# Whole-array products instead of pairs of 64-column tiles in two windowed attention blocks

## The diff under test

The value products of both blocks, and the projection and the MLP output of the first block, are issued as one product over all tokens of a tile: 128 columns of the array instead of two products of 64 columns each. In the last block the value product takes the padded 2 x 64 columns. `halves` is gone. The projection and the MLP output of the last block keep their form (98 columns). What is computed and what waits for what stay the same.

```diff
-        def halves(tokens, t):
-
-            if FULL:
-                return [(slice(SLOT * img, SLOT * (img + 1)), tokens[:, t, img, :]) for img in range(2)]
-            return [(slice(0, TOKENS), tokens[:, t, :, :].rearrange("p i n -> p (i n)"))]
-
...
             for t in range(shape.tiles(j)):
-                for img in range(2):
-                    last = pe.matmul(v_ps[SLOT * img:SLOT * (img + 1), t, :, :, :].rearrange(
-                        "p e s d -> p (e s d)"), xn1_t[:, t, img, :], wqkv[:, 2 * C:], start=True, stop=True)
+                last = pe.matmul(v_ps[:, t, :, :, :].rearrange("p e s d -> p (e s d)"),
+                                 xn1_t[:, t, :, :].rearrange("p i n -> p (i n)"), wqkv[:, 2 * C:],
+                                 start=True, stop=True)
             last.then_inc(v_done, 1)
...
             for t in range(shape.tiles(j)):
-                for rows, tokens in halves(att_t, t):
-                    last = pe.matmul(proj_ps[rows, t, :], tokens, wproj[:, :], start=True, stop=True)
+                tokens = att_t[:, t, :, :].rearrange("p i n -> p (i n)")
+                last = pe.matmul(proj_ps[0:TOKENS, t, :], tokens, wproj[:, :], start=True, stop=True)
             last.then_inc(proj_done, 1)
...
                 for t in range(shape.tiles(j)):
-                    for rows, tokens in halves(hid_t[:, i], t):
-                        last = pe.matmul(mlp_ps[rows, t, :], tokens, w2[:, i, :], start=(i == t == 0),
-                                         stop=(i == CHUNKS_OF_HIDDEN - 1), skip_group_check=True)
+                    tokens = hid_t[:, i, t, :, :].rearrange("p i n -> p (i n)")
+                    last = pe.matmul(mlp_ps[0:TOKENS, t, :], tokens, w2[:, i, :], start=(i == t == 0),
+                                     stop=(i == CHUNKS_OF_HIDDEN - 1), skip_group_check=True)
             last.then_inc(mlp_done, 1)
```

## What the kernel has to compute

```python
qkv = layernorm(window(roll(x))) @ qkv_w + qkv_b
attn = softmax(q @ k.T * scale + bias + mask)      # per head, N x N
out = (attn @ v).reshape(N, 96) @ proj_w + proj_b
x1 = x + roll_back(window_merge(out))
h = gelu(layernorm(x1) @ w1 + b1)                  # 96 -> 384
y = x1 + (h @ w2 + b2)                             # 384 -> 96
```

## Where the time went without the edit

| | before |
|---|---|
| time, median of 3 runs | 474.87 us (472.95 to 496.62) |
| span of the profiled execution, slowest core | 470.6 us |
| spans of the 8 cores | 468.6 to 470.6 us |
| PE (TensorE matmul) busy | 445.8 us, 95% |
| PEld (TensorE weight load) busy | 315.7 us, 67% |
| DVE / ACT / POOL busy | 355.3 / 311.1 / 286.6 us |
| chain that ended last, by engine | PE 73%, DVE 11%, POOL 5%, SPq 4% |
| granted TensorE clock | 0.993 to 1.000 of full speed |

### One profiled run, no edit

The page is one execution under the profiler, slowest core; times in us unless marked ns, Lnnn a source line. Parts: engine busy times, 40 slices in busy tenths (PEclk is TensorE's granted clock), DMA queues, the critical chain, the costliest instruction groups (busy, mean ns, idle before and its releaser), DMA issues.

```text
span 470.6 us, 15721 instructions; the slowest of 8 cores (468.6 to 470.6 us)
## 1 busy us (share of the span) xinstructions
PE 445.8 (95%) x6459; PEld 315.7 (67%) x6459; DVE 355.3 (75%) x1254; ACT 311.1 (66%) x540; POOL 286.6 (61%) x413
## 2 busy tenths in 40 slices
PE   6789999999999999899999988999999999999996
PEld 4366777676777676554253456888777888877874
DVE  7878777977788976423736999888888888888762
ACT  1367778787768777563352457777777777777771
POOL 5568688855657442145095469777777777766331
PEclk9999999999999999999999999999999999999999
DMA  6414700000000000044061000000000000000000
GB/s 132 144 14 108 163 8 1 3 2 3 1 3 3 1 3 1 2 102 114 10 170 39 1 3 1 16 15 16 14 15 16 14 16 15 16 14 17 14 14 26
DMA packets 15322, 14.93 MB, mean 32 GB/s; under 512 B 10160, under 2 KB 14036, under 8 KB 14932
## 3 DMA queue, kind: packets, MB, share of 16 engines
q1 hardware_dynamic: 11884, 11.08, 9.4%
q0 software_dynamic: 1536, 2.50, 2.1%
q10 hardware_dynamic: 1832, 0.37, 0.5%
HBM read 6.38 MB, written 2.41 MB: 19 GB/s over the span
## 4 chain that ended last, share of the span: by engine, by line
PE 73%; DVE 11%; POOL 5%; SPq 4%; issue 3%; DMA 2%; ACT 2%; POOLq 0%; ACTq 0%; DVEq 0%
PE bank L570 14%; PE bank L580 11%; PE bank L523 7%; PE bank L513 6%; PE bank L426 6%; PE bank L500 5%; PE bank L544 4%; PE bank L488 4%; PE bank L478 4%; SPq L1496 4%; PE bank L471 4%; PE bank L1597 3%; PE bank L535 2%; DMA first_x_all<-x 2%; POOL last_rstd L779 1%
## 5 line engine op out<-in xcount | busy, mean ns | idle before, releaser
L787 POOL TENSOR_TENSOR first_prob<-first_prob,first_row_max 128x512 f32<-128x512 f32 (+1 forms) x39 | 38.6, 992 | 36.6 <-DVE first_row_max L941 36.3
L787 POOL TENSOR_TENSOR last_prob<-last_prob,last_row_max 128x392 f32<-128x392 f32 x48 | 40.6, 850 | 22.3 <-DVE last_row_max L941 22.3
L779 POOL TENSOR_TENSOR last_rstd<-last_moments,minus_half 98x8 f32<-98x8 f32 (+1 forms) x19 | 27.7, 1456 | 36.9 <-DVE last_moments L887 36.9
L779 POOL TENSOR_TENSOR first_rstd<-first_moments,minus_half 128x8 f32<-128x8 f32 (+2 forms) x17 | 22.2, 1308 | 33.8 <-DVE first_moments L887 33.8
L570 PE MATMUL bank<-last_xn_t,last_w 128*128 128x392 f32 x96 | 41.0, 516 | 1.2 <-ACT last_xn_t L680 1.2
L810 POOL TENSOR_SCALAR last_xn<-last_x_all,last_moments,last_rstd 98x96 f32<-98x96 f32 x56 | 39.8, 718 | 1.5
L1706 POOL DMA_DIRECT2D conv_down<-conv_front x48 | 23.8, 504 | 26.6 <-ACT conv_front L1217 26.3
L570 PE MATMUL bank<-first_xn_t,first_w 128*128 128x512 f32 (+1 forms) x78 | 38.7, 586 | 1.1 <-ACT first_xn_t L680 0.7
L580 PE MATMUL bank<-last_w,last_hid_t 128*98 128x96 f32 x384 | 36.9, 253 | 0.0
L580 PEld LDWEIGHTS bank<-last_w,last_hid_t 128*98 128x98 f32 x384 | 34.6, 167 | 1.8 <-issue 0.2
L680 ACT ACTIVATE last_prob_t<-bank 128x392 f32<-128x392 f32 x48 | 22.2, 503 | 19.5 <-PE bank L513 19.5
(11 more groups left out here) (227 smaller groups left out, 1161.3 us busy)
## 6 DMA issues: line engine op xcount, KB each, us to landing
conv_down<-conv_front SPq DMA_DIRECT2D x48, 50.8 KB, 2.4
conv_down<-conv_front POOLq DMA_DIRECT2D x48, 50.8 KB, 2.2
conv_w_hyper<-L_Wh SPq DMA_DIRECT2D x2, 1188.0 KB, 11.3
y<-last_y SPq DMA_DIRECT2D x16, 147.0 KB
first_x_all<-x SPq DMA_DIRECT2D x1, 1392.0 KB, 7.8
first_x_all<-x SPq DMA_DIRECT2D x1, 768.0 KB, 7.8
first_w<-L_w ACTq DMA_DIRECT2D x2, 144.0 KB
last_w<-L_w SPq DMA_DIRECT2D x2, 144.0 KB
```

Source lines behind the costliest of these rows:

```text
L779: last = pool.tensor_tensor(rstd[:, norms, 0:n], moments[:, 5, norms, 0:n], minus_half[0:TOKENS, norms, 0:n], ALU.pow)
L787: pool.tensor_tensor(logits, logits, row_max[:, s, 0:2 * n].unsqueeze(2).to_broadcast([P, 2 * n, N]), ALU.subtract).then_inc(sub_done, 1)
```

## A guess before measuring

TensorE was taken to bound both attention blocks; +7.5 us in the first and -1.4 us in the last sum to +6 us on an undisturbed 474 us, so 480 us, from 471 to 486.

## Measured

The kernel now needs 0.7% more time.

The kernel became slower by 0.7%: 477.23 us (476.56 to 477.64) against 473.91 us measured beside it, ratio 1.007 with a 95% interval of 1.0049 to 1.0091. One of the four runs of the kernel before took 496.62 us, in a slower state that some executions of any program on 8 cores fall into, and the ratio leaves it out; the other three took 472.62 to 474.87 us. The forecast was 480 us, within 471 to 486.

The account below looks back on a forecast made before the run.

Parts of the forecast that it names:

- Main cause: First block's MLP output as whole products: forecast to grow from 1.98 to 2.69 us per quad, +0.71 us.
- the load and not the stream sets the pace: Whole products on TensorE: weight loading paces records at roughly 0.88 ns a column; the opposite side had 86 ns records, near 464 us.
- The estimate of 112 ns a record: Whole products with 128 columns of weights: 112 ns for each record, against 82 ns for a pair of halves.
- halving the records would not halve the time: First block's value, MLP output and projection: 16, 48 and 16 records become 8, 24 and 8, but halves already run side by side.
- The saving at a change of tile size: First block: two returns to the whole array save 0.14 us each per quad; last block: MLP output 2.25 to 2.07 us.
- value and projection of the first block: Each forecast at 0.90 us per quad of the first block as whole products, +0.09 us twice.
- +0.61 us a quad: First block's net per quad: MLP output +0.71, value and projection +0.09 each, two tile-size returns saving 0.14 us each.
- how many quads count: First block, taken as bound by TensorE throughout: its loss per quad counted over 12.25 quads, +7.5 us.
- The last block: Value adds 0.09 us, MLP output falls from 2.25 to 2.07 us: -0.09 us a quad, -1.4 us over 16 quads.

## Looking back

### Why the direction and the cause held, and two terms were too large

- **Main cause.** The kernel became 0.7% slower (477.23 against 473.91 us) because the first block's MLP output is set by the loading of weights once it uses the whole array. A whole fp32 record with 128 columns of weights follows the one before at 111.7 ns; two 64-column records run side by side in 82.5 ns. Twelve tile-and-chunk products of two records each make 24 x 29 ns = 0.70 us per quad, 1.98 to 2.68 us in the chain of waits. With the MLP output alone put back into halves, the kernel took 473.34 us, 0.9988 of the time before.

- **That the load and not the stream sets the pace** was inferred ahead of the change from 98-column records at 86 ns and from short-stream pairs at 63 ns. Two runs showed it: streaming only 32 of 96 columns left the 24 records at 2.63 us, and loading only 98 of 128 columns took them to 2.08 us. The estimate of 112 ns a record met 111.7. The Trainium skill, "TensorE: Matmul & The Clock Gate", section "LDWEIGHTS (loading the stationary operand)", puts a load at its columns divided by 1.2, in ns, whatever the rows; an estimate by that is 107 ns for 128 columns, and the traces show 109.6 (with 32 columns streamed) to 111.7 ns between records. A load's own record lasts 192 ns and overlaps the next, so the spacing is what is compared.

- **That halving the records would not halve the time** held: the 618 records that went away were halves that had run beside each other.

- **The saving at a change of tile size** held. The forecast had 0.14 us for each return to the whole array: the transposes behind the MLP output fell from 0.59 to 0.44 us, those behind the projection from 0.57 to 0.44 us, and in the last block the unchanged MLP output from 2.25 to 2.08 us. With only the value product of the last block made whole, its quads took 11.86 instead of 11.96 us. The Trainium skill, "TensorEngine Tiling (Array Packing)", section "Key Properties", says that a change of tiling mode drains the engine and that tiles load and multiply in parallel; both agree with these rows, 0.13 to 0.17 us for the first and 82.5 ns a pair for the second.

- **Mis-sized: value and projection of the first block.** They were taken as 8 x 112 = 0.90 us each and came to 0.86 us. The first of their loads now starts under the product ahead, which has the same tile size: at value it starts at 76.00 us and the first product at 76.43 us. Together this is 0.08 us of the difference between the forecast +0.61 us a quad and the measured 14.53 - 14.01 = +0.52 us.

- **Mis-sized, and the larger miss: how many quads count.** The step "+0.61 us a quad over 12.25 quads is +7.5 us" took all of the first block as bound by PE. Only the nine steps of the pipeline from the first MLP output to the last quad are nearly so, and on the profiled core they gave +3.69 us, not 9 x 0.52 = 4.7: the first of them did not lengthen at all (14.64 to 14.53 us), as before the change it already held an idle gap of 0.40 us between two records of the MLP's first layer, the last two, mixed with waits and the short quad, grew by 0.37 and 0.22 us, and the other six by 0.45 to 0.67 us. In the first 45 us PE is busy for 35.4 us, and value and projection run while others are waited for. Behind the nine steps, from 173 us on, the remaining 3.25 MLP outputs share the time with chains through VectorE; up to the first product of the convolutions they added 0.55 us (23.73 to 24.28 us). So the first block cost about 4.2 us on this core and not 7.5.

- **The last block** was forecast at -1.4 us and gave -1.26 us. Forecast +6, measured +3.3. The profiled core's +3.4 us is the sum of +4.24 and -1.26 with two pieces that were not shown to come from the change: 1.09 us more ahead of the first MLP output, where cores differ by over 2 us, and 0.67 us less in the convolutions, where the kernel before waited on this core for a queue of transfers. That the total came so near to the sum of the two blocks is in part chance.

### What to carry to other kernels

Where a small fp32 product is streamed over few columns, compare the streamed columns with the columns of weights: with 128 of weights against 96 streamed the load set the pace here, and two half-width tiles, which ran side by side, beat one product of the whole width although they issue twice the records. Where the two come out even was not measured. Set against this what entering and leaving the tile size costs (0.13 to 0.17 us here): the MLP output's 24 pairs save 24 x 29 ns = 0.70 us as halves, but a run of 8 pairs between whole products saves 0.23 us and pays two changes, about 0.3 us, so it is better whole: the projection of the first block with the transposes behind it took 1.38 us as halves and 1.30 us whole. Halves next to halves share the change: value and MLP output of the first block took 2.79 us with both as halves, and 2.99 us with value whole. The kernel that these rows favour, halves for those two products alone, was not run. And multiply a gain or loss per step only by the steps in which that engine is hardly ever idle; here the first block lost as much as 8 of its 12.25 quads would.

### What the runs showed of the hardware that had not been expected

In the run that streamed only 32 columns, the granted clock fell for a stretch in the middle of uninterrupted matmuls. Stretches of that kernel on core 3, a quad each (us, PE busy, granted clock, DMA):

```profile
77.45:93.64 16.19, 16.19 (x175) 0.89 0.00 1
93.64:108.15 14.51, 14.51 (x175) 1.00 0.00 1
```

Its chain of waits inside the first of them:

```profile
79.17 2.63 PE bank L575 x24
81.80 0.83 PE bank L507 x4
82.63 1.71 PE bank L472 x2
```

Line 472, the query product, takes 1.71 us there and 0.86 us in the next quad, as at 1.2 against 2.4 GHz. PE had been busy without a gap before, and the same records stand ahead of both quads' line 472. All eight cores were granted 0.972 to 0.989 over that execution, against 0.993 to 0.996 in the change's. Since the missing output channels also alter the values that later stages see, what brought the clock down was not isolated.
